# Two neighbour buffers per chunk and a base made one stage earlier, in an image kernel on one core

## The diff under test

Each chunk gets two neighbour buffers, `ha` for even taps and `hb` for odd ones. After `product(n, k)` the buffer just read is reloaded for tap k + 2, 32 partitions at a time. The base is computed by VectorE in the distance stage, from the normed quarters that are still in SBUF, and stored over x in HBM (`x1d`); the fold loads it chunk by chunk, and VectorE adds it while it empties PSUM. GpSimd is left with the gathers, and ScalarE no longer empties PSUM.

```diff
-        ff = ring(4, CF); fx = ring(4, CF); hh = ring(4, HF)
+        ff = ring(4, CF); fb = ring(2, CF); ha = ring(4, HF); hb = ring(4, HF)
...
@@ sync, distance stage
+                load_x1_quarter(1)
...
+                def store_base(i):
+                    sp.wait_ge(S[f"base_ready{i}"], 1)
+                    sp.dma_start(pairs(x1d, 16 * i, 16), quarter(i)).then_inc(S[f"base_stored{i}"], 16)
...
+                    if g == 1:
+                        store_quarter(1)
+                    if g == 2:
+                        store_quarter(3)
+                        store_base(0)
+                    if g == 3:
+                        sp.wait_ge(S["base_stored0"], 16)
+                        load_x1_quarter(2)
+                    if g == 4:
+                        store_base(1)
+                    if g == 6:
+                        store_quarter(2)
                     if g == 7:
+                        store_base(3)
+                    if g == 8:
+                        store_base(2)
+                        sp.wait_ge(S["base_stored1"], 16)
+                        load_quarter(xnext, 0, next_loaded)
+                    if g == 9:
+                        sp.wait_ge(S["base_stored2"], 16)
+                        load_quarter(xnext, 1, next_loaded)
...
@@ gpsimd, fold
+                def following(n, k):
+                    i = 6 - k
+                    h, loaded = (hb, S[f"hb_loaded{n % 4}"]) if k % 2 else (ha, S[f"ha_loaded{n % 4}"])
+                    pool.wait_ge(S["y_ready"], y_at(n, k))
+                    pool.indirect_dma_start(h[n % 4][16 * i:16 * i + 32, :], None, src,
+                                            bass.IndirectOffsetOnAxis(ap=idxr[:, i, n:n + 1], axis=0)).then_inc(loaded, 16)
...
                 for n in range(0, NF, 2):
-                    for k in range(1, 9):
-                        load_neighbours(n, k)
-                        load_neighbours(n + 1, k)
...
+                    for k in range(7):
+                        following(n, k)
+                        following(n + 1, k)
+                        if k in (0, 2, 4, 6) and n + 2 < NF:
+                            (first_a, first_a, first_b, first_b)[k // 2](n + 2 + k // 2 % 2)
...
@@ vector, distance stage
+                def base(i):
+                    dve.wait_ge(S[f"xn_stored{i}"], 16)
+                    both = xs[i].rearrange("p (r a) c -> p r (a c)", a=2)
+                    link(nc.vector.tensor_tensor(both, both, cr, ALU.mult))
+                    nc.vector.tensor_tensor(xs[i], xs[i], mr, ALU.add).then_inc(S[f"base_ready{i}"], 1)
...
@@ vector, fold
                 def finish(n):
-                    dve.wait_ge(S["out_ready"], n)
                     dve.wait_ge(S["summed"], y_at(n, 8))
-                    dve.wait_ge(S["base_ready"], n + 1)
-                    b0 = 4 * (n % 2)
+                    dve.wait_ge(S[f"fb_loaded{n % 2}"], 16 * (n // 2 + 1))
+                    if n >= 2:
+                        dve.wait_ge(S[f"out_stored{n % 2}"], 16 * (n // 2))
                     for q in range(4):
...
                         above(n, k)
+                        if k == 0 and n:
+                            finish(n - 2)
                         above(n + 1, k)
+                        if k == 0 and n:
+                            finish(n - 1)
```

More of the change, by code:

```diff
@@ L46, in const_layout @@
     widths = dict(ident=128, avg=128, ones=128, icol=96, i72=NW,
-                  bmask=NW, self8=8, w8=8, jrow=9, ktab=9, ctab=NF, rep=128, sela=9, selk=81, base=NF,
-                  cnt=3 * C, left=6 * C, sel=15 * NW, sele=6 * NW)
+                  bmask=NW, self8=8, w8=8, jrow=9, ktab=9, rep=128, sela=9, selb=9, low=2, selk=81, base=NF,
+                  cnt=2 * C, left=6 * C, sel=15 * NW, sele=6 * NW)
     at, out = 0, {}
@@ L96, in const_table @@
     chunk = (FR * np.arange(NF) - 2) * C + PAD
-    put("ctab", g[:, None] * MC * PLANE + chunk[None])
     p = np.arange(128)
@@ L100, in const_table @@
     put("sela", (p[:, None] // MG == np.arange(9)[None]) * 1.0)
+    put("selb", (p[:, None] // MG + p[:, None] // 112 == np.arange(9)[None]) * 1.0)
+    put("low", np.stack([p % 32 < MG, p % 32 >= MG], axis=1) * 1.0)
     i, k, j = p[:, None, None] // MG, np.arange(9)[None, :, None], np.arange(9)[None, None]
@@ L112, in const_table @@
     put("left", np.broadcast_to(left.reshape(1, -1), (128, 6 * C)))
-    put("cnt", np.broadcast_to((np.arange(1, 4)[:, None] * cols[None]).ravel(), (128, 3 * C)))
+    rows_ = np.full((64, 2), 3.0)
+    rows_[0], rows_[63] = (1, 2), (2, 1)
+    put("cnt", np.tile(rows_, (2, 1))[:, :, None] * cols[None, None])
     return t
@@ L157, in motif_kernel @@
         small = sb("small", [128, 1920])
-        cnt = sb("cnt", [128, 3, C])
+        cnt = sb("cnt", [128, 2, C])
+        crow = sb("crow", [128, 2, C])
         ident_b = sb("ident_b", [128, 128], BF16)
@@ L163, in motif_kernel @@
         idxa = sb("idxa", [128, NF], U32)
-        idxb = sb("idxb", [MG, 9, NF], U32)
+        idxb = sb("idxb", [128, NF], U32)
+        idxr = sb("idxr", [2 * MG, 7, NF], U32)
         arena = sb("arena", [128, ARENA])
@@ L170, in motif_kernel @@
         QUARTER = 16 * 2 * C
-        xs = [arena[:, o:o + QUARTER].rearrange("p (r c) -> p r c", c=C) for o in (14016, 20784, 26928, 33072)]
+        xs = [arena[:, o:o + QUARTER].rearrange("p (r c) -> p r c", c=C) for o in (20784, 26928, 20784, 33072)]
         bst = arena[:, 18432:18432 + GROUPS * 48].rearrange("p (g n) -> p g n", g=GROUPS)
-        xg = [arena[:, o:o + QUARTER].rearrange("p (r c) -> p r c", c=C) for o in (20784, 26928)]
+        xg = [arena[:, o:o + QUARTER].rearrange("p (r c) -> p r c", c=C) for o in (26928, 20784)]
         bsx = arena[:, 33072:33072 + GROUPS * 24].rearrange("p (g n) -> p g n", g=GROUPS)
@@ L265, in motif_kernel @@
         ia = small[:, 924:924 + NF]
+        tr = small[0:2 * MG, 960:974].rearrange("p (a j) -> p a j", a=2)
+        tb_ = small[:, 974:983]
+        cb = small[:, 983:984]
+        ib = small[:, 984:984 + NF]
         CF = FR * C
@@ L278, in motif_kernel @@
         ff = ring(4, CF)
-        fx = ring(4, CF)
-        hh = ring(4, HF)
+        fb = ring(2, CF)
+        ha = ring(4, HF)
+        hb = ring(4, HF)
         yy = ring(2, CF)
@@ L298, in motif_kernel @@
                  "g_out gi_ready sq_done best_ready bt_done offc_ready rep_done ff_loaded0 ff_loaded1 ff_loaded2 "
-                 "ff_loaded3 hh_loaded0 hh_loaded1 hh_loaded2 hh_loaded3 y_ready z_ready g_ready summed "
-                 "base_ready taken out_ready out_stored0 out_stored1 cnt_loaded pe_conv "
-                 "sels_loaded dve_chain pool_chain act_chain border_done").split()
+                 "ff_loaded3 fb_loaded0 fb_loaded1 ha_loaded0 ha_loaded1 ha_loaded2 ha_loaded3 "
+                 "hb_loaded0 hb_loaded1 hb_loaded2 hb_loaded3 idx_ready crow_ready y_ready z_ready g_ready summed "
+                 "taken out_stored0 out_stored1 cnt_loaded pe_conv "
+                 "sels_loaded dve_chain act_chain border_done").split()
         S = {n: sem(n) for n in names}
-        keep = {"first_loaded0", "first_loaded1", "first_read", "setup_chain", "setup_dma", "setup_done", "turn_in", "turn_on", "turn_in2", "turn_on2"} | {f"hh_loaded{i}" for i in range(4)}
+        keep = {"first_loaded0", "first_loaded1", "first_read", "setup_chain", "setup_dma", "setup_done", "turn_in", "turn_on", "turn_in2", "turn_on2"} | {f"h{z}_loaded{i}" for z in "ab" for i in range(4)}
         cleared = [S[n] for n in names if n not in keep]
@@ L439, in _, with quarter @@
                 load_x1_quarter(3)
+                load_x1_quarter(1)
                 sp.dma_start(sels, cst_d[:, lay["sel"][0]:lay["sel"][0] + 21 * NW]).then_inc(S["sels_loaded"], 16)
+                def quarter(i):
+                    return xs[i].rearrange("p (r a) c -> p r (a c)", a=2)
                 def store_quarter(i):
@@ L470, in _ @@
                                      planes[ki:ki + HM, 8 * g:8 * g + 8, :]).then_inc(S[f"fk_loaded{g % 2}"], 16)
-                    if g in (4, 5):
-                        store_quarter(g - 2)
-                    if g == 7:
[L475 to L481, removed]
+                    if g == 1:
[10 more added lines that the diff above has]
+                        store_quarter(2)
+                    if g == 7:
+                        store_base(3)
[6 more added lines that the diff above has]
+                        load_quarter(xnext, 1, next_loaded)
+                    if g in (11, 13):
+                        i = (11, 13).index(g)
+                        sp.wait_ge(S["next_read"], i + 1)
+                        load_quarter(xnext, 2 + i, next_loaded)
+                for i in range(4):
+                    sp.wait_ge(S[f"base_stored{i}"], 16)
                 fin = xnd[PAD:PAD + IMG].rearrange("(g i n f) -> n i g f", g=MG, i=MC, n=NF)
@@ L486, in load_image, with load_base @@
```

(115 more changed lines are left out.)

33 lines of the change are left out of this document (7 added, 26 removed).

## What the kernel has to compute

```python
slices = [feature[:, :, ki:ki + Hm, kj:kj + Wm] for ki in range(K) for kj in range(K)]
patches = jnp.stack(slices, axis=2)
motif = patches.reshape(B, G, Cg * 9, L).reshape(B, G, 9, Cg, L)
gram = jnp.einsum('bgjcl,bgjdl->bgjcd', motif, motif)
...
nn_idx = jnp.argmin(d2, axis=-1)
u_max = jnp.max(nn_idx, axis=-1)
c_max = jnp.sum(nn_idx == u_max[..., None], axis=-1).astype(feature.dtype)
motif_nn = jnp.take_along_axis(motif, u_max[..., None, None], axis=3)
term = jnp.floor(motif * motif_nn * c_max[..., None, None] / Cg)
...
out_ser = motif * batch_mask + term
ser2 = out_ser.reshape(B, G, 9 * Cg, L).reshape(B, G, Cg, 9, Hm, Wm)
for k in range(K * K):
    ki, kj = (k // K, k % K)
    out = out.at[:, :, :, ki:ki + Hm, kj:kj + Wm].add(ser2[:, :, :, k])
...
x = x + _L1_conv_ref(_gn(x))
```

## The kernel as it stood

| what | value |
|---|---|
| median of three runs | 18591.73 us |
| profiled execution, its own time | 18583.21 us |
| its span | 18581.3 us |
| busy: PE, DVE, ACT, POOL | 15043.2, 10827.4, 5833.5, 4230.3 us |
| mean granted TensorE clock | 0.851 |
| chain that ended last: PE, DMA, DVE | 57%, 20%, 15% |
| of it, the gathers by idxb | 17% |
| DVE L989, 128x6144 multiply, x24 | 6558 ns each |
| DVE L1105, 128x384 add out of PSUM, x64 | 550 ns each |
| hardware DMA queue q1, software queue q0 (gathers) | 1434.08 MB, 251.73 MB |

### One profiled run, no edit

One profiled execution on the slowest core, in us unless ns is written; L12 is line 12 of the kernel. 1 busy time (PEld: TensorE's weight loads), 2 busy tenths in 40 slices (PEclk: granted clock), 3 DMA queues, 4 the chain that ended last, 5 costly groups with the idle time before them and its releaser, 6 DMA issues.

```text
span 18581.3 us, 190937 instructions
## 1 busy us (share of the span) xinstructions
PE 15043.2 (81%) x75288; PEld 9717.2 (52%) x75288; DVE 10827.4 (58%) x17451; ACT 5833.5 (31%) x9328; POOL 4230.3 (23%) x2149
## 2 busy tenths in 40 slices
PE   8987789877898778987789777898778977789777
PEld 3575445743457444574445743457434574345743
DVE  7625776257662576625767257672576725767257
ACT  3332333323333233332233322333223332233322
POOL 0013500135001350013500135001350013500135
PEclk9878898788987888878889788897888978889788
DMA  2154321643216432164321643216432164321633
GB/s 69 57 164 106 82 45 55 169 103 81 47 53 169 103 82 47 54 168 105 80 47 54 170 104 79 46 54 175 100 80 45 54 176 99 80 44 54 183 96 78
DMA packets 1101932, 1698.71 MB, mean 91 GB/s; under 512 B 43298, under 2 KB 967330, under 8 KB 1100964
## 3 DMA queue, kind: packets, MB, share of 16 engines
q1 hardware_dynamic: 1049764, 1434.08, 29.1%
q0 software_dynamic: 51200, 251.73, 5.7%
HBM read 1282.98 MB, written 402.66 MB: 91 GB/s over the span
## 4 chain that ended last, share of the span: by engine, by line
PE 57%; DMA 20%; DVE 15%; issue 5%; POOL 1%; ACT 1%; SPq 1%; POOLq 0%; DVEq 0%; ACTq 0%
DMA arena<-x_normed,idxb 17%; PE bank L1174 16%; PE bank L1269 9%; DVE arena L1081 8%; PE bank L1195 6%; PE bank L1196 6%; PE bank L1227 5%; PE bank L1208 5%; DVE arena L1092 4%; PE bank L1255 1%; PE bank L1311 1%; PE bank L1236 1%; DMA arena<-x_normed 1%; PE bank L1237 1%; PE bank L1239 1%
## 5 line engine op out<-in xcount | busy, mean ns | idle before, releaser
L1311 PE MATMUL bank<-arena,cst 128*128 128x380 f32 x9120 | 3757.5, 563 | 1785.9 <-DVE arena L1092 1785.6
L1311 PEld LDWEIGHTS bank<-arena,cst 128*128 128x128 f32 x9120 | 1955.5, 222 | 3156.2 <-DVE arena L1092 1969.2
L933 DVE SCALAR_TENSOR_TENSOR arena<-arena,dwt 128x512 f32<-128x512 f32 x5376 | 3594.2, 747 | 0.0
L1081 DVE SCALAR_TENSOR_TENSOR arena<-arena,small 128x1520 f32<-128x1520 f32 (+2 forms) x1152 | 2492.5, 2203 | 1607.1 <-DMA arena<-x_normed,idxb 1525.9
L827 ACT ACTIVATE arena<-arena 128x1520 f32<-128x1520 f32 (+2 forms) x1152 | 1672.2, 1453 | 4571.6 <-DVE arena L1081 4524.5
L1174 PE MATMUL bank<-arena,diag 128*128 128x512 f32 x6912 | 3061.0, 597 | 0.0
L605 POOL DMA_INDIRECT arena<-x_normed,idxb x1024 | 1770.4, 1729 | 2676.2 <-DVE arena L1081 2520.9
L579 POOL TENSOR_TENSOR arena<-arena 128x384 f32<-128x384 f32 x512 | 505.6, 997 | 8148.5 <-ACT arena L783 8047.1
L1269 PE MATMUL bank<-arena 126*120 126x216 f32 x9728 | 1866.2, 353 | 581.6 <-ACT arena L792 394.0
L1174 PEld LDWEIGHTS bank<-arena,diag 128*128 128x128 f32 x6912 | 1279.9, 189 | 1775.1 <-issue 1775.1
L1092 DVE SCALAR_TENSOR_TENSOR arena<-arena 128x1520 bf16<-128x1520 f32 (+2 forms) x1152 | 2089.2, 1848 | 89.9 <-ACT arena L827 88.2
(11 more groups left out here) (155 smaller groups left out, 13049.4 us busy)
## 6 DMA issues: line engine op xcount, KB each, us to landing
arena<-x_normed SPq DMA_DIRECT2D x384, 756.0 KB
arena<-in_x SPq DMA_DIRECT2D x36, 3072.0 KB, 17.6
v_pieces<-arena SPq DMA_DIRECT2D x128, 768.0 KB, 3.3
arena<-v_pieces SPq DMA_DIRECT2D x192, 512.0 KB, 17.9
arena<-in_x SPq DMA_DIRECT2D x128, 768.0 KB, 5.9
x_rows<-arena SPq DMA_DIRECT2D x128, 768.0 KB, 4.3
arena<-x_rows SPq DMA_DIRECT2D x32, 3072.0 KB, 18.0
x_normed<-arena SPq DMA_DIRECT2D x32, 3072.0 KB, 14.7
```

The source lines that it names most:

```text
L933: ins = nc.vector.scalar_tensor_tensor(a, tap(t, j), dwt[:, t, j:j + 1], a, ALU.mult, ALU.add)
L1081: nc.vector.scalar_tensor_tensor(rows(yy[n % 2])[:, r0:r1, kj:kj + WM], a, ck[:, k:k + 1], z, ALU.mult, ALU.mult).then_inc(S["y_ready"], 1)
L1311: last = mm(dst, wgt, rows(src)[:, a:z, kj:kj + WM], start=False, stop=(k == 8), skip_group_check=True)
```

## Timing with the edit

New time over old: 0.9653, so faster.

The changed kernel takes 17942.47 us (median of 4 runs, 17936.9 to 17954.99), against 18589.51 us for the kernel before on the same chip: ratio 0.9653, 95% interval 0.9636 to 0.967. It is faster by 647 us, about half of what was forecast. The profiled spans are 18581.3 and 17943.6 us, 638 us apart.

What follows compares the result with a forecast made beforehand. VectorE's products and comparisons were taken to set the fold's pace; the fold saves 218 us an image, the distance stage loses 50, so 8 x (218 - 50) = 1340 us less: 17250 us, 8 times in 10 between 16900 and 17650.

Steps and rivals of the forecast that it cites:

- Two things left VectorE's path in the fold: Fold: gathers start a product earlier, with about 12 us instead of about 5, and GpSimd stops computing.
- a tap of two chunks: Fold: two products and two comparisons cost 3.52 + 3.39 = 6.9 us, 72 taps 497 us an image.
- The emptying of PSUM on VectorE: Fold: VectorE takes over 64 additions of 0.55 us, 35 us an image.
- I add 35 us for remaining waits: Fold: 35 us an image for nearly doubled gather bytes on busy DMA engines and TensorE's wait at each chunk pair.
- a mean DMA share of 0.38: Fold before the change: DMA engines already busy for 0.38 of the stage, a reason given for the remaining waits.
- 218: Fold: predicted saving per image, from 785 us to about 567 us.
- the forecast's 785 us for the fold before: Fold before the change: VectorE's products and comparisons, busy and idle, 785 us an image for 144 of each.
- I put this at 50 us an image: Distance stage: loss from VectorE's eight added passes and four 3 MB stores and waits ahead of strip loads, 50 us.
- The way in which the kernel would have become slower: Fold: doubled gathers saturate DMA, idle before products stays 200 us an image; 8 x 61 us more, 19080 us; slower 0.04.
- The 74 us an image that it put on GpSimd's disturbance: Fold, in the slower case: only GpSimd's disturbance of VectorE is won, 74 us an image.

## Review

### Why the prediction was right in direction and wrong in size

The direction was right, the size was not: 1340 us were forecast, 647 us came, and the time of 17942 us lay above the range of 16900 to 17650 us. The fold became 1355 us shorter in all and the stages before it 718 us longer.

**The main cause of the gain, forecast rightly.** Two things left VectorE's path in the fold: gathers that started only after the previous product, and GpSimd's arithmetic beside VectorE's instructions. Putting each back alone shows what it is worth. With the gather of the neighbours started one product later again, the changed kernel took 481 us longer (span 18424.3 against 17943.6 us). With GpSimd multiplications put back beside VectorE, and nothing reading their result, it took 404 us longer (18347.6 us), as products went from 1775 to 2282 ns. The two together make 885 us of the 1573 us by which products, comparisons and their waits shrank (2008.3 + 750.2 + 1946.9 us instead of 2492.5 + 1607.1 + 2179.1). No run puts both back at once, so it is not shown whether the other 688 us come from the two acting together or from another part of the change. The forecast put a tap of two chunks at 6.9 us, 497 us an image for products and comparisons; they take (2008.3 + 1932.4) / 8 = 493 us. The emptying of PSUM on VectorE was put at 35 us and takes 31 us.

**Engines that share.** That VectorE slows beside GpSimd is also what the Trainium skill says (GPSIMD Engine Reference, Specifications): the two share their SBUF interfaces, with contention for VectorE instructions that have two SBUF inputs. The products have two, and this trace agrees: before the change two of them took 3.52 us alone and 6.57 us beside GpSimd.

**First step that failed: "I add 35 us for remaining waits".** This term of the forecast stood for all waits in the fold, per image. VectorE's idle time there is (750.2 + 14.5 + 25.2) / 8 = 99 us an image, 63 us of it for reloads of the neighbour buffers and 17 us for the first gathers of a stage. The forecast saw the gathers' bytes nearly double, and took a mean DMA share of 0.38 for room enough. After the change the share is 0.69 over a pair of chunks, and not even: it reaches 0.93 and later falls to 0.19, and the reloads land after 12.5 us in the median instead of 5.3, as long as the 12 us that the second buffer gives. It is not the reload's own size alone: halving it took 182 us from the idle time, cutting the large first gathers of the next chunks took 249 us, and cutting the base loads, which go by the sync engine's queue and not by GpSimd's, took 403 us. The Trainium skill (DMA: Bandwidth & Descriptors, Issuing engines are not separate DMA queues) says that transfers of all engines run on the same 16 DMA engines and interleave. The last of these runs agrees: with fewer bytes on the sync engine's queue, GpSimd's reloads landed after 7.8 us in the median instead of 12.5. So the fold saved 170 us an image instead of 218: 64 us more waiting, less the 4 us each by which taps and emptying were put too high, and less 8 us of emptying that the forecast's 785 us for the fold before had left out.

**Second step that failed: "I put this at 50 us an image".** This was the forecast loss of the distance stage, which lost (500 + 45 + 65) / 8 = 76 us. The cause was named, waits of the sync engine ahead of the strip loads, but not followed through the queue. In one image's stage two strip loads stood behind the store of a base that VectorE was still making, and TensorE waited 22.67 and 31.98 us. With four entries of that queue moved behind the strip loads, and every transfer and computation kept, the kernel took 17595.02 us, its span was 362 us shorter than the changed kernel's, and TensorE's idle time there fell from 1081 to 743 us. So order, not bytes, made most of this loss. The 65 us, 8 an image, come from the next image's statistics, which the change takes one strip later: a pass of 8.39 us now stands in front of the sums of squares.

**Not foreseen.** TensorE's products of q and k wait 108 us longer in all, for nothing that the profile shows, in a stage that the change leaves alone; no run shows why.

The three add up: 8 x (218 - 170) + 8 x (76 - 50) + 108 = 700 us, against 693 us between forecast and result. The way in which the kernel would have become slower, DMA engines so full that the idle time before the products stays at 200 us an image, happened only in part: it fell from 201 to 94 us. The 74 us an image that it put on GpSimd's disturbance are 76 by its own rows.

### What to carry to other kernels

When a buffer is doubled to hide a transfer, read how the DMA load lies in time within one period, not only its mean, and count transfers of every queue: those that nobody waits for yet can delay those that are needed next. When a transfer is put into an in-order queue, ask for each entry when its wait ends and what stands behind it; a store of something not yet computed blocks loads that were ready. Moving arithmetic off GpSimd can pay even where nothing waits for its result, since it lengthens VectorE's instructions beside it: here by 794 us beside 1741 us of multiplications, half of it hidden in VectorE's waits.

### What the runs showed of the hardware that was not expected

The base loads cost the gathers far more than their bytes: 83 MB less on the hardware queue took 403 us from VectorE's idle time, 142 MB less on the gathers' own queue only 249 us; no run shows why. GpSimd's multiplications with both inputs from one tile disturbed VectorE as the former ones did: products of 2282 ns in the mean, 2203 ns before the change. And the waits before the products of q and k were 430 us in the changed kernel, 415 us with the queue reordered and 322 us before the change, though that code was the same. There are 67 of them before and 69 after, for the most part at the same places of the program, and they became longer (4.8 to 6.2 us in the mean); no run here shows why.
